# A graph-attention layer on one core: visits of 64 nodes from each chunk's least destination, node state in DRAM, and the mask made by ScalarE

### What is the reference?

```python
dst = jnp.minimum((1250 * uniform((40000,)) ** 2.0).astype(int32), 9999); sort both by dst
x = x * rsqrt(mean(x * x) + EPS) * rms_w;  x = x @ W_down          # 1250 x 256
xl = (x @ Wl).reshape(n, 4, 64);  xr = (x @ Wr).reshape(n, 4, 64)
msg = xl[src] + xr[dst];  act = where(msg > 0, msg, 0.2 * msg)
e = einsum('ehd,hd->eh', act, att)
m = segment_max(e, dst);  p = exp(e - m[dst])
denom = segment_sum(p, dst);  alpha = p / (denom[dst] + 1e-16)
out = segment_sum(alpha * xl[src], dst).reshape(n, 256) @ W_up
```

### Which lines change?

A visit is now a chunk against a window of 64 nodes that begins at the chunk's least destination (further windows of 64 follow until the chunk's last destination is covered). TensorE's 128 output partitions of the score rows, maxima and sums hold 64 nodes twice, two heads in each half. The visit's xr rows, maxima and sums are loaded from DRAM, and maxima and sums are stored back, by SyncE's queue; a load waits for the store of the visit before. The third bf16 part of the 64 nodes' xr lies in the other 64 partitions, so two matmuls replace three. The one-hots by edge are made by VectorE in one operation instead of nine of ScalarE; the mask moves from VectorE to ScalarE. The visit table is built anew for this, chunks are padded in front instead of behind, and the state is copied to DRAM at the start and back to SBUF at the end. The table's construction and the declarations are left out of the diff here.

```diff
@@ -42,7 +42,12 @@
-    MAXV = NT * NCH + U
+    WN = 64
+    NW = -(-N // WN)
+    MAXV = NCH * NW + U
+    MH = MAXV // 2
+    VOID = NT * P
+    ROWS = (NT + 1) * P
 ...
-        ROW_BANK = (4, 6, 5)
+        ROW_BANK = (6, 4, 5, 6)
+        Z_BANK = 5
         xl_dram = nc.dram_tensor("xl_rows", (NT * P, XW), F32, kind="Internal").ap()
+        xr_dram = nc.dram_tensor("xr_rows", (ROWS, 3 * HID), BF16, kind="Internal").ap()
+        acc_dram = nc.dram_tensor("acc_rows", (ROWS, SUMS), F32, kind="Internal").ap()
+        m_dram = nc.dram_tensor("max_rows", (ROWS, HEADS), F32, kind="Internal").ap()
 ...
+            sp.wait_ge(xr_ready, 1)
+            sp.dma_start(xr_dram.rearrange("(t p) n -> p t n", p=P), xr3.rearrange("p t s n -> p t (s n)")).then_inc(xr_out, 16)
+            sp.wait_ge(xr_out, 16)
 ...
+            def sp_edges(at):
+                v, u = at.v, at.u
+                c, b = chunk_of(sp, v), base_of(sp, v)
                 sp.wait_ge(idx_seen, v + 1)
                 sp.wait_ge(idx_free, v + 1)
-                sp.sem_inc(idx_turn, 1)
+                sp.sem_inc(sp_turn, 1)
                 sp.dma_start(idx[u], src[:, bass.ds(c, T)]).then_inc(idx_in[u], 16)
                 sp.wait_ge(drow_free, v + 1)
+                sp.sem_inc(sp_turn, 1)
                 sp.dma_start(drow, dst[bass.ds(c * P, CH)].rearrange("(o n) -> o n", o=1).broadcast_to((P, CH)))\
                     .then_inc(drow_in, 16)
-            run_visits(sp, lambda at, after, then: sp_front(at), lambda at, before, after, then: sp_front(at), lambda at: None)
+                sp.dma_start(dst_c[u], dst_cols[:, bass.ds(c, T)]).then_inc(drow_in, 16)
+                sp.wait_ge(xr_free, v + 1)
+                sp.sem_inc(sp_turn, 1)
+                sp.dma_start(xr_w[u][0:WN, :, :].rearrange("p s n -> p (s n)"), xr_dram[bass.ds(b, WN), 0:2 * HID]).then_inc(xr_in[u], 16)
+                sp.dma_start(xr_w[u][WN:P, 0, :], xr_dram[bass.ds(b, WN), 2 * HID:3 * HID]).then_inc(xr_in[u], 16)
+            def halves(dram, b, w):
+                return [dram[bass.ds(b, WN), a * w:(a + 1) * w] for a in range(2)]
+            def load_maxima(b):
+                for a, rows in enumerate(halves(m_dram, b, HH)):
+                    sp.dma_start(m_w[a * WN:(a + 1) * WN, :], rows).then_inc(m_in, 16)
+            def store_maxima(v, b):
+                sp.wait_ge(m_ready, v + 1)
+                sp.sem_inc(sp_turn, 1)
+                for a, rows in enumerate(halves(m_dram, b, HH)):
+                    sp.dma_start(rows, m_n[a * WN:(a + 1) * WN, :]).then_inc(m_out, 16)
+            def load_sums(b):
+                for a, rows in enumerate(halves(acc_dram, b, HH * SLOT)):
+                    sp.dma_start(acc_w[a * WN:(a + 1) * WN, :], rows).then_inc(acc_in, 16)
+            def store_sums(v, b):
+                sp.wait_ge(acc_ready, v + 2)
+                sp.sem_inc(sp_turn, 1)
+                for a, rows in enumerate(halves(acc_dram, b, HH * SLOT)):
+                    sp.dma_start(rows, acc_w[a * WN:(a + 1) * WN, :]).then_inc(acc_out, 16)
+            def sp_front(at, after, then):
+                sp_edges(at)
+                sp.dma_start(m_dram.rearrange("(t p) h -> p t h", p=P), m_all).then_inc(m_out, 16)
+                sp.dma_start(acc_dram.rearrange("(t p) n -> p t n", p=P), acc_all.rearrange("p t h s -> p t (h s)")).then_inc(acc_out, 16)
+                sp.wait_ge(m_out, 16)
+                load_maxima(base_of(sp, 0))
+                sp.wait_ge(acc_out, 16)
+                sp_edges(after)
+                sp_edges(then)
+            def sp_both(at, before, after, then):
+                if then is not None:
+                    sp_edges(then)
+                b_sum, b_before, b = base_of(sp, before.v - 1), base_of(sp, before.v), base_of(sp, at.v)
+                store_maxima(before.v, b_before)
+                sp.wait_ge(m_out, 32 * before.v + 48)
+                sp.sem_inc(sp_turn, 1)
+                load_maxima(b)
+                store_sums(before.v - 1, b_sum)
+                sp.wait_ge(acc_out, 32 * before.v + 48)
+                sp.sem_inc(sp_turn, 1)
+                load_sums(b_before)
+            def sp_last(at):
+                b_sum, b = base_of(sp, at.v - 1), base_of(sp, at.v)
+                store_sums(at.v - 1, b_sum)
+                sp.wait_ge(acc_out, 32 * at.v + 48)
+                sp.sem_inc(sp_turn, 1)
+                load_sums(b)
+                store_sums(at.v, b)
+                sp.wait_ge(acc_out, 32 * at.v + 80)
+                sp.sem_inc(sp_turn, 1)
+            with nc.allow_non_contiguous_dma(reason="two numbers of a node"):
+                run_visits(sp, sp_front, sp_both, sp_last)
             phase(sp, 2)
+            for g in range(NG):
+                sp.dma_start(acc_all[:, 2 * g:2 * g + 2, :, :].rearrange("p t h s -> p t (h s)"),
+                             acc_dram[2 * g * P:(2 * g + 2) * P, :].rearrange("(t p) n -> p t n", p=P)).then_inc(acc_back[g], 16)
 ...
             def pool_front(at):
                 v, n, u = at.v, at.n, at.u
-                for b in range(2):
-                    if b == 0:
-                        pool.wait_ge(idx_in[u], 16 * n + 16)
-                    pool.wait_ge(wg_ready[b], v + 1)
-                    pace = pool.tensor_tensor(pace_pool[:, 2 * u + b:2 * u + b + 1], zero_pool[:], zero_pool[:], ALU.add)
-                    if b == 1:
-                        pace.then_inc(idx_seen, 1)
-                    for t in range(b * HT, b * HT + HT):
-                        pool.indirect_dma_start(gath[u][:, t, :], None, xl_dram[:, :],
-                                                bass.IndirectOffsetOnAxis(ap=idx[u][:, t:t + 1], axis=0)).then_inc(g_in[u][b], 16)
+                pool.wait_ge(idx_in[u], 16 * n + 16)
+                pool.wait_ge(wg_ready[0], v + 1)
+                pool.wait_ge(wg_ready[1], v + 1)
+                pool.tensor_tensor(pace_pool[:, u:u + 1], zero_pool[:], zero_pool[:], ALU.add).then_inc(idx_seen, 1)
+                for t in range(T):
+                    pool.indirect_dma_start(gath[u][:, t, :], None, xl_dram[:, :],
+                                            bass.IndirectOffsetOnAxis(ap=idx[u][:, t:t + 1], axis=0)).then_inc(g_in[u][t // HT], 16)
 ...
             def act_rows(v):
                 act.wait_ge(fold_done, v + 1)
-                for k in range(2 * HEADS):
-                    i, j = k // NJ, k % NJ
-                    rows = score_r[:, j // 2, :].rearrange("p (h f n) -> p h f n", h=HEADS, f=2)[:, 2 * i:2 * i + 2, j % 2, :]
-                    act.wait_ge(bc_ps, 8 * v + k + 1)
-                    act.activation(rows, banks(ROW_BANK[k % 3]).rearrange("p (h n) -> p h n", h=2), ACT.Copy)\
-                        .then_inc(bc_copied, 1)
+                for j in range(NJ):
+                    act.wait_ge(bc_ps, NJ * v + j + 1)
+                    act.activation(score_r[:, j, :, :].rearrange("p i n -> p (i n)"), banks(ROW_BANK[j]), ACT.Copy).then_inc(bc_copied, 1)
 ...
-            def act_edge_hots(at):
-                act.wait_ge(dcol_ready, at.v + 1)
-                act.wait_ge(ohe_free, at.v + 1)
-                hots = oh_e[at.par]
-                for t in range(T):
-                    act.activation(hots[:, t, :], iota_row[:], ACT.Abs, bias=dcol_c[at.u][:, t:t + 1])
-                act.drain()
-                act.activation(hots, hots, ACT.Relu, scale=-1.0, bias=one_act[:]).then_inc(ohe_ready, 1)
+            def act_mask(at):
+                v = at.v
+                act.wait_ge(ohd_ready, v + 1)
+                act.activation(mask[at.par], oh_d[at.u], ACT.Identity, scale=BIG, bias=big_neg[:]).then_inc(mask_ready, 1)
 ...
             def act_both(at, before, after, then):
                 act_scores(at.par, at.v)
@@ -621,9 +710,9 @@
                 act_weights(before.v)
                 act_rows(at.v)
                 if after is not None:
+                    act_mask(after)
                     act_relu(after.v, 0)
                     act_relu(after.v, 1)
-                act_edge_hots(at)
 ...
-            def dve_entry(at):
-                at.load_window(dve)
-                at.load_chunk(dve)
             def dve_one_hots(at):
-                v, w, c, par = at.v, at.w, at.c, at.par
-                dve.wait_ge(drow_in, 16 * v + 16)
-                dve.tensor_scalar(oh_d[at.u], drow, win_node[:, bass.ds(w, 1)], None, ALU.is_equal)
-                dve.tensor_scalar(xr_w[par].rearrange("p s n -> p (s n)"), xr3[:, bass.ds(w, 1), :, :].rearrange("p o s n -> p (o s n)"),
-                                  1.0, None, ALU.mult).then_inc(ohd_ready, 1)
-                dve.tensor_scalar(dcol_c[at.u], dcol[:, bass.ds(c, T)], win_base[:, bass.ds(w, 1)], -1.0, ALU.subtract, ALU.mult)\
-                    .then_inc(dcol_ready, 1)
+                v, u = at.v, at.u
+                base = base_p[:, bass.ds(v, 1)]
+                dve.wait_ge(drow_in, 32 * v + 32)
```

(216 more changed lines are left out.)

200 lines of the change are left out of this document (90 added, 110 removed).

### What did one profiled run look like?

The page is one execution under the profiler, slowest core; times in us unless marked ns, Lnnn a source line. Parts: engine busy times, 40 slices in busy tenths (PEclk is TensorE's granted clock), DMA queues, the critical chain, the costliest instruction groups (busy, mean ns, idle before and its releaser), DMA issues.

```text
span 1723.4 us, 26275 instructions
## 1 busy us (share of the span) xinstructions
PE 1545.5 (90%) x8329; PEld 1030.2 (60%) x8329; DVE 1220.7 (71%) x3387; ACT 587.6 (34%) x1156; POOL 448.9 (26%) x467
## 2 busy tenths in 40 slices
PE   2957988899889988877799999998999999999997
PEld 1633555555555555544587779765676766666673
DVE  6664777777777777756276867778686877686773
ACT  0104777777777777742211111101110000000000
POOL 0008777777777777400000000000000000000000
PEclk9987999999999999988899999999999999999999
DMA  5015444434444444322100000341122121111131
GB/s 194 0 46 146 126 113 114 116 112 111 115 120 120 117 111 114 81 88 108 49 15 28 14 27 14 126 151 47 51 90 90 41 90 42 41 41 42 43 112 46
DMA packets 51854, 140.19 MB, mean 81 GB/s; under 512 B 14492, under 2 KB 18076, under 8 KB 51808
## 3 DMA queue, kind: packets, MB, share of 16 engines
q0 software_dynamic: 21120, 63.66, 13.7%
q1 hardware_dynamic: 30688, 75.95, 12.6%
HBM read 127.22 MB, written 12.35 MB: 81 GB/s over the span
## 4 chain that ended last, share of the span: by engine, by line
PE 49%; DVE 3%; PEld 1%; issue 1%; ACT 1%; DVEq 0%; PEldq 0%; DMA 0%; ACTq 0%; SPq 0%
PE ps L1518 15%; PE ps L1500 14%; PE ps L1461 12%; PE ps L1483 3%; PE ps L1428 3%; PE ps L1470 1%; PE ps L1509 1%; DVE arena L1199 1%; DVE arena L1207 1%; PEld ps L1500 1%; PE ps L1437 1%; PEld ps L1483 0%; ACT arena L645 0%; DVE xs L1065 0%; DVE xs L1225 0%
## 5 line engine op out<-in xcount | busy, mean ns | idle before, releaser
L1518 PE MATMUL ps<-slot,arena 128*128 128x512 f32 x480 | 212.4, 601 | 5.3 <-DVE arena L1219 2.9
L1500 PE MATMUL ps<-arena,slot 128*128 (+2 forms) x960 | 206.6, 376 | 2.9 <-ACT arena L696 2.9
L588 ACT ACTIVATE arena<-ps 128x512 bf16<-128x512 f32 x352 | 189.9, 592 | 46.4 <-PE ps L1353 46.4
L517 POOL DMA_INDIRECT arena<-xl_rows,arena x176 | 189.3, 1076 | 46.7 <-issue 40.8
L517 POOL DMA_INDIRECT slot<-xl_rows,arena x176 | 187.6, 1066 | 46.7 <-issue 40.8
L1500 PEld LDWEIGHTS ps<-arena,slot 128*128 128x128 f32 x960 | 182.7, 191 | 23.4 <-issue 3.7
L1199 DVE SCALAR_TENSOR_TENSOR arena<-arena 128x128 f32<-128x128 f32 x640 | 171.5, 346 | 13.1 <-DMA arena<-comp_rows 8.6
L1377 PE MATMUL ps<-arena 128*128 128x260 f32 x704 | 170.2, 394 | 2.4 <-DVE arena L983 2.4
L1518 PEld LDWEIGHTS ps<-slot,arena 128*128 128x128 f32 x480 | 92.7, 194 | 116.0 <-issue 112.4
L1309 PE MATMUL ps<-arena 128*128 128x512 bf16 x528 | 134.2, 391 | 20.6 <-DVE arena L944 20.6
L1377 PEld LDWEIGHTS ps<-arena 128*128 128x128 f32 x704 | 132.2, 193 | 32.2 <-issue 9.7
(11 more groups left out here) (243 smaller groups left out, 2243.4 us busy)
## 6 DMA issues: line engine op xcount, KB each, us to landing
arena<-comp_rows SPq DMA_DIRECT2D x40, 576.5 KB, 3.7
arena<-in_dst SPq DMA_DIRECT2D x44, 512.0 KB, 4.2
slot<-in_down_t POOLq DMA_DIRECT2D x3, 2048.0 KB, 8.6
slot<-in_up POOLq DMA_DIRECT2D x3, 2048.0 KB, 8.8
comp_rows<-arena SPq DMA_DIRECT2D x10, 576.5 KB, 3.0
xs<-in_x SPq DMA_DIRECT2D x4, 1024.0 KB, 10.3
out<-xs SPq DMA_DIRECT2D x4, 1024.0 KB
arena<-xl_rows,arena POOLq DMA_INDIRECT x176
```

The source lines that it names most:

```text
L517: pool.indirect_dma_start(gath[u][:, t, :], None, xl_dram[:, :], bass.IndirectOffsetOnAxis(ap=idx[u][:, t:t + 1], axis=0)).then_inc(g_in[u ...
L588: act.activation(rows, banks(ROW_BANK[k % 3]).rearrange("p (h n) -> p h n", h=2), ACT.Copy)\
L1500: last = pe.matmul(banks(6, 2)[:, j * GT:j * GT + n], dn_s[q][:, k, j * P:(j + 1) * P], hg[:, k, :], start=(k == 0), stop=(k == KD - 1))
L1518: last = pe.matmul(banks(2 + 2 * i + n), v_t[:, b, i * P:(i + 1) * P], up_s[q][:, b, n * 512:(n + 1) * 512], start=(b == 0), stop=(b == EB ...
```

### What were the times without the change?

| | value |
|---|---|
| measured, median of 3 runs | 1723.08 us (1719.01 to 1723.09) |
| profiled execution, its own time | 1725.27 us |
| span of the profile | 1723.4 us |
| PE busy over the span | 1545.5 us (90%) |
| DVE busy over the span | 1220.7 us (71%) |
| ACT busy over the span | 587.6 us (34%) |
| visits (loads of `in_dst`) | 44 |

### Did it help?

Slower: a run takes 10.3% more time than it did.

The changed kernel takes 1899.54 us (median of four executions, 1897.86 to 1902.18) against 1723.09 us: ratio 1.1028, 95% interval 1.1002 to 1.1054, so 176 us slower. The profiled execution's span is 1896.2 us.

The account below looks back on a forecast made before the run. TensorE was taken as the limit, a visit falling from 13.5 to 10.8 us: 594 us becomes 432 (40 visits) or 475 (44), plus 15 us at borders, giving 1576 or 1619. Predicted 1595 us, between 1550 and 1670.

Parts of the forecast that it names:

- The chain through SyncE: In each visit, SyncE stores, waits for and loads maxima, then sums, behind a destinations load: about 10.6 us, mostly hidden.
- The way to the other side: Slower case, chance 0.05: small strided transfers take 5 us or more, setting some 14 us a visit, about 1760 us.
- TensorE's work: TensorE's busy time in a visit was to fall from 12.2 us to about 10.5 us.
- The destination matmuls: On TensorE in each visit, four of twelve go, saving a third of 2.9 us, 0.95 us a visit.
- The weighted sums: On TensorE in each visit, 260 columns in two halves of 130, taken at the same 3.9 us.
- The spreading matmuls: On TensorE in each visit, half of sixteen go, saving 0.8 us of 1.57.
- GpSimd's floor: In each visit, GpSimd's eight gathers of 1.07 us set its least time near 9.5 us.
- The number of visits: Falls from 44 to 40 if no chunk spills over its window, stays 44 if one does; 40 slightly likelier.
- 15 us for copying at the borders: Copying xr, maxima and sums to DRAM and back at the stage's borders adds about 15 us.
- the prediction's own sum: 44 x 13.5 = 594 us of visits becomes 432 or 475, plus about 15 us: about 1576 or 1619 us.

### Why was the prediction wrong?

It forecast 1595 us, faster; the kernel takes 1899.54 us against 1723.09, 10.3% slower. The main cause: the change gives SyncE thirteen transfers, five reads of the visit table and two waits in every visit, all in one instruction stream, and that stream takes 17.47 us, longer than the 13.52 us that a whole visit took before (means of 43 steps). With the state's stores and loads left out, and all else of the change kept, the kernel took 1651.39 us; with four more table reads on SyncE and nothing else it took 1985.69 us; with the five loads of edges and xr rows issued by ScalarE it took 1748.23 us; with those loads issued by SyncE between the store of the maxima and the wait for it, 1805.42 us.

- **"The chain through SyncE takes about 10.6 us and is mostly hidden": this step failed.** It priced the chain by landing times alone, 3.2 + 3.2 + 4.2 us, and gave SyncE no time of its own. The trace shows the reverse weighting: of some 17.8 us from 200 to 880 us only 5.9 are waits for landing, and 11.9 are SyncE's own: thirteen issues (five loads at 0.33 to 0.50 us, and four steps of two transfers each at about 0.6 us a transfer) take 6.85 us, the stretches with the five reads of the table 3.85 us, the gaps between neighbouring issues 1.16 us. The large load of destinations, counted as 4.2 us in the chain, did not stand in it: VectorE, which waits for it and for the small load behind it, went on at 507.36, before the store of the maxima was issued at 507.52, and SyncE does not wait for it.

```profile
507.36 0.23 DVE L1019 TENSOR_SCALAR arena<-arena 128x8 f32<-128x8 int32 x1 [1.39 <-DMA arena<-in_dst_cols]
507.52 1.25 SPq L500 DMA_DIRECT2D max_rows<-arena  x2
```

- **The way to the other side was named, with the wrong mechanism.** It said that small transfers of 5 us or more would make a chain of 14 us and 1760 us. The maxima's store took 3.8 us on average from its last issue until SyncE went on, and the sums' 2.2 us, near what was priced; the larger part of the time came from issues and reads. On landing times the Trainium skill's page "SBUF — State Buffer", section "The DMA setup-cost knee", says that every transfer pays a roughly fixed 2 us, mostly for completion. The sums' store agrees (2.0 us in the visit shown), the store of maxima, 0.5 KB for each half, takes nearly twice that (3.8 us).
- **TensorE's work: the total came near, two of its terms did not.** It was put at 10.5 us a visit for 12.2. Without the state traffic, at a clock of 0.95, it was busy 176.62 us of 200, which is 176.62 / 200 x 11.66 = 10.3 us a visit. The destination matmuls fell as forecast (35.2 us for 17 visits, 2.07 us each). The weighted sums, taken to stay at 3.9 us, fell to 2.0: in two halves of 64 nodes and 130 columns they overlap, 32 matmuls of 273 ns and more in 2.02 us (36.2 us for 17 visits, 2.1 us each, with the state traffic left out). The spreading matmuls, taken to halve from 1.57 us, did not fall: 26.3 us for 17 visits is 1.55 us, eight of them now taking as long as sixteen before. So some 1.8 us more and 0.8 us less than forecast came off; the total of 10.3 us is 0.8 us above what these two would give, and of this the transposes of gathered rows account for some 0.25 us (a matmul of 301 ns for 280 on average), while the rest was not taken apart. That the total came near 10.5 is thus partly luck. In the changed kernel TensorE is idle for 30% of the time and the granted clock is 0.76, between the levels of 1.2 and 2.4 GHz, and a destination matmul takes 579 ns for 380; so its busy time per visit is 12.2 us again (139.82 / 200 x 17.47). That is an effect and not the cause: the clock was 0.95 with the state traffic left out, with the same matmuls.
- **"GpSimd's floor is near 9.5 us": too low.** Without the state traffic GpSimd was the limit at 11.66 us a visit. Eight gathers of about 1.09 us each have a gap of some 0.28 us ahead of them, 2.2 us a visit. The gap stood in the profile before as well, in the idle column of the gathers (15.9 us for 60 of them, 13.7 with nothing to wait for), and was not counted. That floor alone would have made the forecast later by about 1 us a visit (11.66 for 10.8), some 40 us; it did not turn the sign.
- **The number of visits: the likelier guess missed, the other was given.** 40 visits were held slightly likelier than 44; the trace has 44 loads of destinations. In the reference's inputs the last chunk's destinations run from 1185 to 1249, which is 65 nodes, one more than a window holds, so there are 41 visits, rounded up to 44. This costs four visits, 70 us here at 17.47 us each, and is not what turned the sign: 40 at 17.47 is still more than 44 at 13.52 (699 to 595).
- **"15 us for copying at the borders": about right.** Outside the stretch from first to last load of destinations the spans are 1896.2 - 751.4 = 1144.8 and 1723.4 - 581.5 = 1141.9 us, 3 us apart. The copy of the state to DRAM falls inside it: the first three steps from load to load take 37.8 us for 29.3, though other things than the copy differ there too. Together that is some 11 us.

For 44 visits and a chain hidden behind TensorE the prediction's own sum gave 1619 us, and the kernel with the state traffic left out took 1651.39. So the savings on the compute engines were there; the state traffic through SyncE, which has no row among the busy engines of the page, cost 248 us. The Trainium skill's page "Perfetto Trace Analysis", section "DMA Optimizations", says that balancing transfers over the engines that can issue them may help when making descriptors and not moving data is the limit. The kernel with five loads on ScalarE agrees, with 151 us less.

What stays open: why the maxima's store takes nearly twice as long as the sums'. Its place behind the large load of destinations in the same queue is not the reason: with that load issued by ScalarE it still took 4.0 us on average. How the stretches with reads split between the reads, the semaphore steps and the branch is known only for four added reads, 0.55 us each. The change was not tried with its smaller windows alone, without the state in DRAM at every visit.

### What carries over to other kernels?

Give the engine that issues transfers a time budget per iteration like any other: number of issues times their width in the queue's timeline, plus every read of a register from a table, plus every wait in its stream, and compare the sum with the iteration, because the busy share of the page leaves all of it out. Two halves of a tile that go as two transfers cost two issues. If the sum is too long, spread the issues over queues first (151 us here); moving them into a wait helped less (94 us), as another engine then waited for what they load.

### What did the runs show of the hardware?

- One more read of a table entry into a register of SyncE took 0.55 us (seven reads' stretch takes 4.27 us on average, that of three 2.09), more than the issue of a plain load (0.33 to 0.50 us).
- A pair of transfers of 64 rows with offsets from a register mostly took 1.21 to 1.25 us to issue, whether each held 0.5 KB or 32.5 KB.
- After two stores of 8 bytes a row from 64 partitions, 0.5 KB each, SyncE went on 3.8 us after the last issue on average (4.4 in the visit shown); after two of 520 bytes a row, 32.5 KB each, 2.2 us after it (2.0 in the visit shown).
- Matmuls that fill the two halves of the output's partitions in turn overlap: 32 of them, recorded at 286 ns each on average, are done in 2.01 us, 63 ns each. The weighted sums of one visit, sixteen matmuls of 260 columns before and 32 of 130 after, are these in the timelines of TensorE before and after. The weights are narrower too (64 columns for 128), and which of the two gives the gain was not tested:

```profile
501.27 3.79 PE L1377 MATMUL ps<-arena 128*128 128x260 f32 x16
```

```profile
507.87 2.01 PE L1444 MATMUL ps<-arena 128*64 128x130 f32 x32
```

- The spreading matmuls lost an overlap. Sixteen of them before took 23.0 us for 14.6 visits at a mean of 273 ns, which is 98 ns of busy time each; eight with the state traffic left out took 26.3 us for 17 visits at 273 ns, 193 ns each. Before, two in a row read different groups of 32 partitions; after, both read the same group. That this is the reason was not tested.
